# Exponentials one query tile earlier in ScalarE's queue, and the probability remainder ahead of the other VectorE work of its step, in a causal attention block on Trainium2

## The chip, the core and the metric

The program runs on one core of a Trainium2 chip. Its engines each work through their own queue in order and hand work to one another by semaphores: TensorE (PE, matmuls; PEld is its weight load), VectorE (DVE), ScalarE (ACT), GpSimd (POOL) and the DMA queue of SyncE (SP). The metric is the device time of one launch in microseconds (us), lower is better.

## The reference, cut to what matters

```python
h = layernorm(x) * (1 + ca) + sa                    # x: 2 x 1024 x 256
q, k, v = h @ W_Q + b_Q, h @ W_K + b_K, h @ W_V + b_V   # 16 heads of 128
scores = einsum('bqhe,bkhe->bhqk', q, k) / sqrt(128)
scores = where(causal, scores, -100000.0)
attn = softmax(scores)                              # over keys
z = einsum('bkhe,bhqk->bqhe', v, attn)
x = x + ga * (einsum('bqhe,hed->bqd', z, W_O) + b_O)
h = layernorm(x) * (1 + cb) + sb
x = x + gb * mixture_of_experts(h)                  # 8 experts, top 2, rank 128
```

Nothing of the last two lines is touched. All of it is wanted at nearly float32 precision, so each matmul operand is split into a rounded part ("hi") and the remainder ("lo"), and each product is three matmuls.

## The kernel before

The work has three stages: `prepare` (0 to 26 us), `attend` (26 to 912 us) and `experts` (912 us to the end). Only `attend` changes.

`attend` goes through 8 pairs of heads; a pair has 4 **units** u = 0 to 3 (two batches by two heads), a unit has 8 **steps** q = 0 to 7, one for each tile of 128 queries. Pairs 1 to 6 are a hardware loop. Since the mask is causal, query tile q has q + 1 blocks of 128 keys, so its rows are 128 x 128(q+1) wide: a row of the profile with 128x1024 is tile 7, one with 128x128 is tile 0. I write "tile 0'" for tile 0 of the next unit.

A tile goes through these hands:

1. `score` (PE, into one of two `s_tile`s of PSUM by q % 2) waits for the exponential of the tile two before.
2. `maximum` (DVE): mask on the diagonal block (L1091), maximum of the rest (L1094), `neg_max` (L1098).
3. `exponential` (ACT, L987): reads the `s_tile` and `neg_max`, writes `probs` and the row sum.
4. `invert` (DVE, L1104): one over the row sum.
5. `half_hi` (POOL, L685 and L687): the probabilities rounded to fp16, and the scaled inverse.
6. `half_lo` (DVE, L1137): what the rounding left off. I call it the **remainder**.
7. two DMA transposes (SP, L647) into `pT`, and, for four tiles at a time, `attend_values` (PE, `z_bank`).

PE fills its time with **pieces** of other work, given by tables of (step, what, k). For an even unit:

```python
PIECES_EVEN = [(0, "wo", 0), (1, "wo", 1), (2, "proj", 0), (3, "proj", 1), (4, "z", 1), (5, "z", 0),
               (6, "wo", 2), (6, "proj", 2), (7, "proj", 3), (7, "wo", 3)]
```

An odd unit has "v" where this has "wo". `proj` projects queries and keys of the next unit, `v` the values of the next head pair or batch, `wo` is the output projection, `z` is probabilities times values. All pieces but `z` take turns in two banks, `p_bank` 0 and 1, in the order of the table, so a piece waits (`bank_free`) until the piece two before it has been emptied. `proj` and `z` results are emptied by two engines: ACT writes the hi part (`hi_projection` L996, `hi_z` L1012), then DVE the lo part (`lo_projection` L1122, `lo_z` L1145). `v` and `wo` results are emptied by ACT alone (`take_values` L1001, `take_projected` L1017). I call ACT's part the **take** and DVE's part the **eviction**; ACT and DVE meet a `z` piece one step later than PE issues it. `out_project` k = 2 (`wo` 2) also waits for `z_lo` of the `z` 1 piece.

The order on each engine is written out by a `pair` function that runs over the steps of `schedule`:

- PE, step q: `score(q + 2)`, then the pieces.
- ACT, step q: `exponential(q + 1)`, then the takes.
- DVE, step q: `maximum(q + 2)`, `invert(q + 1)`, then the evictions, then `half_lo(q)`. In step (2, 2), after the eviction, it also computes the next pair's value scale (`bound`), and in the last pair it does gates and statistics after `half_lo`.
- POOL, step q: `half_hi(q + 1)`, then parts of the value split, the weight split and sums.

`probs` and `halves` have four slots each, and `exponential` waits until the remainder four tiles before is done.

Of the kernel before, what the change touches and what calls it, by code (L numbers as in the profile page):

```python
# [69 lines left out]
def pieces_of(first, last, u):  # L70
    if last and u == UNITS - 1:
        return numbered(PIECES_END)
    if first and u == 0:
        return numbered(PIECES_START)
    return numbered(PIECES[u % 2])

def wait(eng, sem, value):

    if isinstance(value, int) and value <= 0:  # L80
        return
    eng.wait_ge(sem, value)
# [388 lines left out]
def attend(nc, sb, sem, g):  # L471
# [10 lines left out]
    AHEAD, SLOTS = 2, 4  # L482
    with ExitStack() as scope:
# [44 lines left out]
        def tiles_to(i, u, q):  # L528
            return UNITS * QT * i + QT * u + q + 1
# [20 lines left out]
        def after(i, u, q, n):  # L550

            t = QT * u + q + n
            return i + t // (UNITS * QT), t // QT % UNITS, t % QT
# [7 lines left out]
        def target(i, u, what, k):  # L561

            if what == "z":
                return (i, u) if k == 0 else before_unit(i, u)
            if what == "proj":
                return next_unit(i, u)
            if what == "v":
                return (i, 1) if u == 1 else (i + 1, 0)
            if what in ("h1", "h2", "router"):
                return (0, 0)  # L570
            return {0: (i - 1, 1), 2: (i, 0), 3: (i, 1)}[u]
# [22 lines left out]
        def schedule(first, last, late=True):  # L594

            for u in range(UNITS):
                for q in range(QT):
                    pieces = [(n, what, k) for n, (at, what, k) in pieces_of(first, last, u) if at + (late and what == "z") == q]
                    left = QT * (UNITS - u) - q - 1 if last else QT  # L600
                    yield u, q, pieces, left >= AHEAD, left >= 1

        def bank_of(n, k):
            return z_bank[k] if n is None else p_bank[n % 2]
# [20 lines left out]
        with nc.Block() as block:  # L625
# [52 lines left out]
            def _(pool):  # L678
# [46 lines left out]

                def pair(i, first, last):
                    for u, q, _, _, more in schedule(first, last):
                        if (u, q) == (1, 0):

# [249 lines left out]
            def _(act):  # L979
                act_spare = (S["mask_ready"], [act.alloc_register(f"act_until_{n}") for n in range(2)])  # L980
                def exponential(i, u, q):
                    s = q % SLOTS
                    w = (q + 1) * P
                    wait(act, S["max_ready"], tiles_to(i, u, q))
                    bi, bu, bq = after(i, u, q, -SLOTS)
                    wait(act, S["half_lo"], tiles_to(bi, bu, bq))
                    nc.scalar.activation(probs[s][:, 0:w], s_tiles[q % 2][:, 0:w], ACT.Exp, bias=neg_max[:, s:s + 1],  # L987
                                         scale=SCALE, accum_out=row_sum[:, s:s + 1]).then_inc(S["exp_done"], 1)
# [10 lines left out]
                def take_values(bank, i, b, k):  # L999
                    wait_apart(act, act_spare, (S["v_psum"], v_to(i, b, k)), (S["v_lo"], v_to(i, b, k) - 2))  # L1000
                    nc.scalar.activation(v_out[k % 2], bank[:, :], ACT.Copy, scale=v_scale[:, bass.ds(i, 1)]).then_inc(S["v_out"], 1)  # L1001

                def square_values(i):
                    wait_apart(act, act_spare, (S["raw_qkv_in"], 16 * (i + 1)), (S["norm_psum"], i))
                    nc.scalar.activation(squares[:, :, :].rearrange("p c n -> p (c n)"), raw_qkv[:, 2, :],
                                         ACT.Square).then_inc(S["wv_squares"], 1)
# [32 lines left out]
                TAKE = {"proj": hi_projection, "v": take_values, "z": hi_z, "h1": hi_h1, "h2": hi_h2, "wo": take_projected}  # L1039

                def pair(i, first, last):
                    for u, q, pieces, _, more in schedule(first, last):
                        if more:
                            exponential(*after(i, u, q, 1))
                        if first and (u, q) == (1, 0):
                            act.wait_ge(S["h1_lo"], NORM1_BANKS - EARLY)
                        if last and (u, q) == FIRST_UP_AT:
                            act.wait_ge(g["wa_in"], 16)
                            nc.scalar.activation(w_a_first[0], raw[:, 0:FIRST * KC * RANK], ACT.Copy).then_inc(S["first_up_hi"], 1)
                        if last and (u, q) in SQUARE_AT:  # L1050

                            n = SQUARE_AT.index((u, q))
                            act.wait_ge(S["h2_full"], KC * (n + 1))
                            act.wait_ge(S["res_ready"], 4)
                            nc.scalar.activation(square[n], full[n], ACT.Square).then_inc(S["squared"], 1)
                        for n, what, k in pieces:
                            if what in TAKE and not (what == "wo" and last and u == UNITS - 1):
                                TAKE[what](bank_of(n, k), *target(i, u, what, k), k)
                        if not last and (u, q) == (2, 1):
                            square_values(i)  # L1060
# [3 lines left out]
                    hi_h1(z_bank[k], 0, 0, EARLY + k)  # L1064
                for k in range(2):
                    take_values(p_bank[k % 2], 0, 0, k)
                exponential(0, 0, 0)
                for k in range(2, 4):
                    hi_projection(p_bank[k % 2], 0, 0, k)
                for k in range(2, 4):  # L1070
# [10 lines left out]
            def _(dve):  # L1081
# [3 lines left out]
                def maximum(i, u, q):  # L1085
                    s = q % SLOTS
                    t = s_tiles[q % 2]
                    n = tiles_to(i, u, q)
                    wait_apart(dve, dve_spare, (S["scores"], n))
                    diag = t[:, q * P:(q + 1) * P]  # L1090
                    v.tensor_tensor_reduce(out=diag, in0=diag, in1=mask[:, :], scale=1.0, scalar=-3e38, op0=ALU.add,  # L1091
                                           op1=ALU.max, accum_out=m_diag[:, s:s + 1]).then_inc(S["partial_max"], 1)
                    if q:
                        v.tensor_reduce(out=m_rest[:, s:s + 1], in_=t[:, 0:q * P], axis=AX.X,  # L1094
                                        op=ALU.max).then_inc(S["partial_max"], 1)
                    wait(dve, S["partial_max"], (2 * QT - 1) * UNITS * i + (2 * QT - 1) * u + 2 * q + 1)
                    other = m_rest if q else m_diag
                    v.tensor_scalar(neg_max[:, s:s + 1], m_diag[:, s:s + 1], other[:, s:s + 1], -SCALE,  # L1098
                                    ALU.max, ALU.mult).then_inc(S["max_ready"], 1)

                def invert(i, u, q):
                    s = q % SLOTS
                    wait(dve, S["exp_done"], tiles_to(i, u, q))
                    v.reciprocal(inv_sum[:, s:s + 1], row_sum[:, s:s + 1]).then_inc(S["inv_ready"], 1)  # L1104
# [27 lines left out]
                def half_lo(i, u, q):  # L1132

                    s = q % SLOTS
                    wait(dve, S["half_hi"], tiles_to(i, u, q))
                    wait(dve, S["inv_scaled"], tiles_to(i, u, q))
                    v.scalar_tensor_tensor(out=halves[s][:, 1, 0:q + 1, :], in0=probs[s][:, 0:(q + 1) * P].rearrange("p (k n) -> p k n", n=P),  # L1137
                                           scalar=inv_scaled[:, s:s + 1], in1=halves[s][:, 0, 0:q + 1, :],
                                           op0=ALU.mult, op1=ALU.subtract).then_inc(S["half_lo"], 1)
# [90 lines left out]
                def pair(i, first, last):  # L1230
                    for u, q, pieces, ahead, more in schedule(first, last):
                        if ahead:
                            maximum(*after(i, u, q, AHEAD))
                        if more:
                            invert(*after(i, u, q, 1))
                        if first and (u, q) == (1, 0):
                            dve.wait_ge(S["h1_lo"], NORM1_BANKS - EARLY)
                        for n, what, k in pieces:
                            if what in TAKE and (what != "wo" or last and u == UNITS - 1):
                                TAKE[what](bank_of(n, k), *target(i, u, what, k), k)  # L1240
                        if not last and (u, q) == NORMS_AT:
                            bound(i)
                        half_lo(i, u, q)
                        if first and u == 0:
                            if q < 2:
                                center1(q)
                        if last:
                            towards_experts(u, q)
# [479 lines left out]
```

## Time and profile before

| | |
|---|---|
| median of 3 runs | 1035.39 us (1034.97 to 1035.54) |
| the profiled execution's own time | 1034.97 us |
| its span, first to last instruction | 1033.2 us |
| PE busy | 936.6 us, 91% |
| DVE busy | 809.6 us, 78% |
| POOL busy | 658.8 us, 64% |
| ACT busy | 481.6 us, 47% |

The span is cut into stages by the loops. In `attend` a pair of heads takes 104.4 us, again and again, so one pair read closely stands for six. Busy shares tell which engine is full; what a change of order is worth is read from the waits of PE and from the time order of ACT and DVE where PE's next piece hangs on them.

### The profile page before, as it was taken

The page shows a single profiled execution, that of the slowest core. Times are in us where ns is not written, and L with a number is a line of the kernel's source. Part 1 is how long each engine was busy: PE and PEld are TensorE (multiplying, and loading weights), DVE is VectorE, ACT ScalarE, POOL GpSimd, SP SyncE. Part 2 cuts the span into 40 slices and gives each one's busy share as a digit, 9 for nine tenths or more (in the row PEclk, how much of TensorE's full clock was granted, in tenths as well). Part 3 has the DMA queues.
Part 4 walks back from the last instruction along what each step waited for, and adds up shares of the span by engine and source line. Part 5 has one row for each costly group of instructions (what it writes and reads, how often), then busy time and mean ns, then how long its engine had stood idle before and what let it go on. Part 6 is the DMA issues. An engine that isn't in the chain of part 4 may idle for free. (4 is left out here: it accounts for less than half of the span.)

```text
span 1033.2 us, 20161 instructions
## 1 busy us (share of the span) xinstructions
PE 936.6 (91%) x5441; PEld 739.0 (72%) x5441; DVE 809.6 (78%) x2114; ACT 481.6 (47%) x953; POOL 658.8 (64%) x851
## 2 busy tenths in 40 slices
PE   5889898989999999999999999999999995888997
PEld 5677676767777677777777777777777674667886
DVE  7588786887788778877887788778879978677666
ACT  2465454544554455445554454445544443233432
POOL 2468675766676767676767676767676776244534
PEclk9899999999999999999999999999999997798999
DMA  5255455555544454445544554455445572420001
GB/s 174 58 89 96 89 132 89 95 91 97 127 93 90 91 129 96 89 87 128 101 84 87 128 101 85 89 128 99 87 86 102 133 134 55 77 72 1 22 21 41
DMA packets 322102, 94.80 MB, mean 92 GB/s; under 512 B 312433, under 2 KB 318705, under 8 KB 321905
## 3 DMA queue, kind: packets, MB, share of 16 engines
q1 hardware_dynamic: 322032, 94.08, 44.1%
q14 instruction: 51, 0.41, 0.1%
q8 instruction: 19, 0.31, 0.1%
HBM read 16.42 MB, written 2.10 MB: 18 GB/s over the span
## 5 line engine op out<-in xcount | busy, mean ns | idle before, releaser
L685 POOL TENSOR_SCALAR halves<-probs,inv_sum 128x128 f16<-128x128 f32 (+7 forms) x256 | 222.8, 870 | 256.2 <-issue 171.4
L1137 DVE SCALAR_TENSOR_TENSOR halves<-probs,inv_scaled,halves 128x128 f16<-128x128 f32 (+7 forms) x256 | 264.5, 1033 | 45.3 <-POOL inv_scaled L687 45.0
L987 ACT ACTIVATE probs<-s_tile,neg_max 128x128 f32<-128x128 f32 (+7 forms) x256 | 188.9, 738 | 200.1 <-DVE neg_max L1098 199.3
L1094 DVE TENSOR_REDUCE m_rest<-s_tile 128x1 f32<-128x128 f32 (+6 forms) x224 | 153.1, 684 | 0.0
L814 PE MATMUL s_tile<-k_hi,q_hi 128*128 128x512 f32 (+3 forms) x384 | 139.5, 363 | 13.7 <-ACT probs L987 13.2
L814 PE MATMUL z_bank<-pT,v_hi 128*128 128x512 f16 (+3 forms) x384 | 127.2, 331 | 23.1 <-DMA pT<-halves 22.0
L815 PE MATMUL s_tile<-k_lo,q_hi 128*128 128x512 f32 (+3 forms) x384 | 134.2, 349 | 0.0
L816 PE MATMUL s_tile<-k_hi,q_lo 128*128 128x512 f32 (+3 forms) x384 | 133.5, 348 | 0.0
L815 PE MATMUL z_bank<-pT,v_hi 128*128 128x512 f16 (+3 forms) x384 | 126.7, 330 | 0.0
L816 PE MATMUL z_bank<-pT,v_lo 128*128 128x512 f16 (+3 forms) x384 | 123.3, 330 | 0.0
L814 PE MATMUL p_bank<-h_hi,w_qkv_hi 128*128 128x512 f32 x256 | 104.2, 407 | 15.0 <-POOL w_qkv_lo L718 10.0
L1091 DVE CUSTOM_DVE_ANT_0 s_tile<-s_tile,mask 128x128 f32<-128x128 f32 x256 | 74.6, 291 | 53.9 <-PE s_tile L816 52.5
L815 PE MATMUL p_bank<-h_lo,w_qkv_hi 128*128 128x512 f32 x256 | 101.5, 397 | 0.0
L816 PE MATMUL p_bank<-h_hi,w_qkv_lo 128*128 128x512 f32 x256 | 100.9, 394 | 0.0
L814 PEld LDWEIGHTS s_tile<-k_hi,q_hi 128*128 128x128 f32 x384 | 73.6, 192 | 31.5 <-ACT probs L987 21.8
L695 POOL TENSOR_TENSOR acc<-acc,projected 128x512 f32<-128x512 f32 x60 | 92.8, 1546 | 0.0
L814 PEld LDWEIGHTS z_bank<-pT,v_hi 128*128 128x128 f16 x384 | 37.8, 98 | 67.5 <-issue 40.4
L814 PE MATMUL p_bank<-w_o_hi,z_hi 128*128 128x256 f32 x256 | 77.5, 303 | 9.1 <-DVE z_lo L1145 4.7
L687 POOL TENSOR_SCALAR inv_scaled<-inv_sum 128x1 f32<-128x1 f32 x256 | 84.9, 332 | 0.0
L703 POOL TENSOR_TENSOR v_lo<-x_first,v_hi 128x512 f16<-128x512 f32 x64 | 78.1, 1220 | 5.5
L815 PEld LDWEIGHTS s_tile<-k_lo,q_hi 128*128 128x128 f32 x384 | 73.9, 193 | 8.5
L816 PEld LDWEIGHTS s_tile<-k_hi,q_lo 128*128 128x128 f32 x384 | 73.4, 191 | 8.5
(228 smaller groups left out, 2264.2 us busy)
## 6 DMA issues: line engine op xcount, KB each, us to landing
pT<-halves SPq DMA_TRANSPOSE x512, 2.6
raw<-in_wqkv SPq DMA_DIRECT2D x7, 768.0 KB, 4.9
raw<-in_wo SPq DMA_DIRECT2D x8, 256.0 KB, 2.9
out<-acc SPq DMA_DIRECT2D x3, 512.0 KB, 3.0
acc<-in_x SPq DMA_DIRECT2D x2, 512.0 KB, 4.9
wm<-in_wmod SPq DMA_DIRECT2D x1, 1024.0 KB, 9.0
acc<-in_x SPq DMA_DIRECT2D x1, 1024.0 KB, 11.2
raw<-in_wa SPq DMA_DIRECT2D x1, 1024.0 KB, 5.3
```

The costliest lines, as they stand in the source:

```text
L685: pool.tensor_scalar(halves[s][:, 0, 0:q + 1, :], probs[s][:, 0:(q + 1) * P].rearrange("p (k n) -> p k n", n=P), inv_sum[:, s:s + 1], P_SC ...
L687: pool.tensor_scalar(inv_scaled[:, s:s + 1], inv_sum[:, s:s + 1], P_SCALE, None, ALU.mult).then_inc(S["inv_scaled"], 1)
L695: pool.tensor_tensor(dst, dst, projected[k % 2][:, :], ALU.add).then_inc(S["wo_added"], 1)
L703: pool.tensor_tensor(lo, v_out[k % 2], hi, ALU.subtract).then_inc(S["v_lo"], 1)
L814: mm(dst, a[0], b[0], start=start, stop=False)
L815: mm(dst, a[0], b[1], start=False, stop=False)
L816: return mm(dst, a[1], b[0], start=False, stop=stop)
L987: nc.scalar.activation(probs[s][:, 0:w], s_tiles[q % 2][:, 0:w], ACT.Exp, bias=neg_max[:, s:s + 1], scale=SCALE, accum_out=row_sum[:, s:s ...
L1091: v.tensor_tensor_reduce(out=diag, in0=diag, in1=mask[:, :], scale=1.0, scalar=-3e38, op0=ALU.add, op1=ALU.max, accum_out=m_diag[:, s:s + ...
L1094: v.tensor_reduce(out=m_rest[:, s:s + 1], in_=t[:, 0:q * P], axis=AX.X, op=ALU.max).then_inc(S["partial_max"], 1)
L1137: v.scalar_tensor_tensor(out=halves[s][:, 1, 0:q + 1, :], in0=probs[s][:, 0:(q + 1) * P].rearrange("p (k n) -> p k n", n=P), scalar=inv_sc ...
```

## The change

Three things are written in another order; no instruction is added or removed.

- ACT issues in step q the exponential of tile q + 2, not q + 1, still ahead of the takes of step q. Two exponentials, not one, stand ahead of the first step.
- DVE issues the remainder of tile q right after `maximum(q + 2)` and `invert(q + 1)`, ahead of the step's evictions and `bound`.
- PE, POOL and SP keep their order.

```diff
@@ act: pair
-                    for u, q, pieces, _, more in schedule(first, last):
-                        if more:
-                            exponential(*after(i, u, q, 1))
+                    for u, q, pieces, ahead, _ in schedule(first, last):
+                        if ahead:
+                            exponential(*after(i, u, q, AHEAD))
@@ act: ahead of the first pair
-                exponential(0, 0, 0)
+                for q in range(AHEAD):
+                    exponential(0, 0, q)
@@ dve: pair
                         if first and (u, q) == (1, 0):
                             dve.wait_ge(S["h1_lo"], NORM1_BANKS - EARLY)
+                        half_lo(i, u, q)
                         for n, what, k in pieces:
                             if what in TAKE and (what != "wo" or last and u == UNITS - 1):
                                 TAKE[what](bank_of(n, k), *target(i, u, what, k), k)
                         if not last and (u, q) == NORMS_AT:
                             bound(i)
-                        half_lo(i, u, q)
```

ScalarE's queue at the end of an odd unit, steps 4 to 7, before (128x896 is the exponential of tile 6, `x_first` the take of a `v` piece):

```order
L987 ACTIVATE probs,row_sum<-s_tile,neg_max 128x896
L1012 ACTIVATE z_hi<-z_bank,biases 128x512
L987 ACTIVATE probs,row_sum<-s_tile,neg_max 128x1024
L1012 ACTIVATE z_hi<-z_bank,biases 128x512
L1001 ACTIVATE x_first<-p_bank,v_scale 128x512
L996 ACTIVATE k_hi<-p_bank,biases 128x512
L987 ACTIVATE probs,row_sum<-s_tile,neg_max 128x128
L996 ACTIVATE q_hi<-p_bank,biases 128x512
```

and the same place now:

```order
L987 ACTIVATE probs,row_sum<-s_tile,neg_max 128x896
L987 ACTIVATE probs,row_sum<-s_tile,neg_max 128x1024
L1012 ACTIVATE z_hi<-z_bank,biases 128x512
L987 ACTIVATE probs,row_sum<-s_tile,neg_max 128x128
L1012 ACTIVATE z_hi<-z_bank,biases 128x512
L1001 ACTIVATE x_first<-p_bank,v_scale 128x512
L996 ACTIVATE k_hi<-p_bank,biases 128x512
L987 ACTIVATE probs,row_sum<-s_tile,neg_max 128x256
L996 ACTIVATE q_hi<-p_bank,biases 128x512
```

The take of `z` 1 now stands behind the exponential of tile 7, the takes of `z` 0, of the `v` piece and of the keys behind that of tile 0', and the take of the queries behind that of tile 1'.

VectorE's queue in step 6 (evictions of `z` 0 and of the keys, remainder of tile 6), before:

```order
L1104 RECIPROCAL inv_sum<-row_sum 128x1
L82 ISA
L1145 ISA
L1145 SCALAR_TENSOR_TENSOR z_lo<-z_bank,biases,z_hi 128x512
L82 REGISTER_ALU
L1122 SCALAR_TENSOR_TENSOR k_lo<-p_bank,biases,k_hi 128x512
L1137 SCALAR_TENSOR_TENSOR halves<-probs,inv_scaled,halves 128x896
```

and now (the line numbers of this kernel are one higher):

```order
L1105 RECIPROCAL inv_sum<-row_sum 128x1
L1138 SCALAR_TENSOR_TENSOR halves<-probs,inv_scaled,halves 128x896
L82 ISA
L1146 ISA
L1146 SCALAR_TENSOR_TENSOR z_lo<-z_bank,biases,z_hi 128x512
L82 REGISTER_ALU
L1123 SCALAR_TENSOR_TENSOR k_lo<-p_bank,biases,k_hi 128x512
```

The remainder moved from behind the two evictions to in front of them; `maximum` of the next step follows the key eviction directly.

## Rows read from the trace of the kernel before

**Rows 1.** Stretches: us, busy of PE, PEld, DVE, ACT, POOL, granted clock, DMA.
```profile
158.00:168.00 10.00, 6.76 (x37) 4.30 (x36) 5.67 (x13) 3.50 (x6) 3.46 (x4) 0.83 0.49 98
400.00:430.00 30.00, 28.03 (x174) 22.14 (x172) 26.97 (x71) 15.26 (x31) 19.95 (x27) 1.00 0.47 93
```

**Rows 2.** PE's waits over the span: us in total, times, longest.
```profile
PE z_bank L814 <- DMA pT<-halves: 22.0, 14, 3.2
PE s_tile L814 <- ACT probs L987: 13.2, 12, 3.0
PE p_bank L814 <- POOL w_qkv_lo L718: 10.0, 7, 1.5
```

**Rows 3.** ACT's longest wait over the span, same columns.
```profile
ACT probs L987 <- DVE neg_max L1098: 199.3, 129, 4.7
```

**Rows 4.** ACT, time order, end of unit 3: start us, us, instruction, idle before.
```profile
451.90 0.68 ACT L1012 ACTIVATE z_hi<-z_bank,biases 128x512 fp32r<-128x512 f32 x1
454.55 1.12 ACT L987 ACTIVATE probs<-s_tile,neg_max 128x1024 f32<-128x1024 f32 x1 [1.96 <-DVE neg_max L1098]
...
455.65 0.68 ACT L1012 ACTIVATE z_hi<-z_bank,biases 128x512 fp32r<-128x512 f32 x1
456.38 0.69 ACT L1001 ACTIVATE x_first<-p_bank,v_scale 128x512 f32<-128x512 f32 x1
457.77 0.69 ACT L996 ACTIVATE k_hi<-p_bank,biases 128x512 fp32r<-128x512 f32 x1 [0.70 <-PE p_bank L816]
458.35 0.36 ACT L987 ACTIVATE probs<-s_tile,neg_max 128x128 f32<-128x128 f32 x1
458.60 0.20 ACT L987 ACTIVATION_READ_ACCUMULATOR probs<-s_tile,neg_max 128x1 f32 x1
```

**Rows 5.** DVE, time order, the same stretch.
```profile
452.96 0.30 DVE L1091 CUSTOM_DVE_ANT_0 s_tile<-s_tile,mask 128x128 f32<-128x128 f32 x1 [1.24 <-PE s_tile L816]
...
454.50 0.73 DVE L1145 SCALAR_TENSOR_TENSOR z_lo<-z_bank,biases,z_hi 128x512 fp32r<-128x512 f32 x1
455.15 1.41 DVE L1137 SCALAR_TENSOR_TENSOR halves<-probs,inv_scaled,halves 128x768 f16<-128x768 f32 x1
456.48 0.29 DVE L1091 CUSTOM_DVE_ANT_0 s_tile<-s_tile,mask 128x128 f32<-128x128 f32 x1
...
456.86 0.21 DVE L1098 TENSOR_SCALAR neg_max<-m_diag 128x1 f32<-128x1 f32 x1
...
458.49 0.75 DVE L1122 SCALAR_TENSOR_TENSOR k_lo<-p_bank,biases,k_hi 128x512 fp32r<-128x512 f32 x1 [0.70 <-ACT k_hi L996]
...
460.75 0.21 DVE L1098 TENSOR_SCALAR neg_max<-m_diag,m_rest 128x1 f32<-128x1 f32 x1
```

**Rows 6.** PE, time order, first matmuls of single pieces, units 2 to 0'.
```profile
435.27 0.39 PE L814 MATMUL p_bank<-w_qkv_hi,h_hi 128*128 128x256 f32 x1 [0.22 <-DVE q_lo L1122]
...
452.66 0.39 PE L814 MATMUL z_bank<-pT,v_hi 128*128 128x512 f16 x1
...
454.63 0.33 PE L814 MATMUL p_bank<-w_qkv_hi,h_hi 128*128 128x256 f32 x1
...
457.86 0.40 PE L814 MATMUL p_bank<-h_hi,w_qkv_hi 128*128 128x512 f32 x1
...
461.83 0.38 PE L814 MATMUL p_bank<-w_o_hi,z_hi 128*128 128x256 f32 x1 [0.32 <-DVE q_lo L1122]
...
466.57 0.50 PE L814 MATMUL s_tile<-k_hi,q_hi 128*128 128x512 f32 x1 [0.92 <-ACT probs L987]
...
481.11 0.39 PE L814 MATMUL p_bank<-w_o_hi,z_hi 128*128 128x256 f32 x1 [0.23 <-DVE z_lo L1145]
```

**Rows 7.** DVE, time order, query eviction and maximum of tile 7 in unit 2.
```profile
415.89 0.74 DVE L1122 SCALAR_TENSOR_TENSOR q_lo<-p_bank,biases,q_hi 128x512 fp32r<-128x512 f32 x1
...
425.48 0.29 DVE L1091 CUSTOM_DVE_ANT_0 s_tile<-s_tile,mask 128x128 f32<-128x128 f32 x1
```

**Rows 8.** ACT, time order, exponential of tile 4 in unit 2.
```profile
415.94 0.80 ACT L987 ACTIVATE probs<-s_tile,neg_max 128x640 f32<-128x640 f32 x1 [0.32 <-DVE neg_max L1098]
```

## The prediction

> **What bounds the kernel now.** I read the shares first (table above): PE is busy 91% of the span, in the middle of `attend` 28.03 of 30 us [rows 1], so PE's order sets the pace and what counts is what makes PE wait. PE's waits over the span come next: the transposes of a `z` 0 piece (22.0 us in 14 waits), exponentials (13.2 in 12), the weight split on POOL (10.0 in 7) [rows 2]. These are what an earlier exponential or an earlier remainder could give back. Then ACT: its longest wait, 199.3 us in 129 waits, is an exponential waiting for `neg_max` [rows 3]. So half of the 256 exponentials already start the moment their maximum is there: ACT, which has little to do, is ahead of DVE, and takes are done while it would otherwise wait. That is the fact on which this prediction turns. Last I read ACT, DVE and PE in time order at the end of a unit [rows 4 to 6], where the chain between the three engines is tightest.
>
> What the reader is to see there: `maximum(7)` starts at 452.96, as soon as `score(7)` is done [rows 5]. PE has just started `z` 0 at 452.66 [rows 6]. The take of `z` 1 ran at 451.90, before the exponential of tile 7 at 454.55; the takes of `z` 0 and of the `v` piece follow at 455.65 and 456.38 and end by 457.07 [rows 4]. PE's third projection (`proj` 3), which needs the bank of that `v` piece, starts at 457.86, 0.8 us later [rows 6]. PE has 0.8 us of slack against ACT there, no more.
>
> **The change, odd unit (u = 1, 3).** No instruction is added, so I follow the new order from 452.96 with durations read from the same rows.
>
> - Step 5. `neg_max` of tile 7 is out at 454.51 and its exponential starts at 454.55 as now: its place cannot be earlier, since `maximum(7)` waits for PE. The take of `z` 1, done at 451.90 now, stands behind it: 455.65 (1.10 later, as the take does now) to 456.33. The remainder of tile 5 fills that time on DVE from 454.50 (1.33 us, [rows 5]). `z_lo` then starts at 456.36, not 454.50, and with 0.65 us for it `maximum(0')` starts at 457.01, not 456.48.
> - Step 6. `neg_max(0')` comes 0.59 later (456.48 to 456.86 plus 0.21), so the exponential of tile 0' starts at 457.63 and takes 0.45 (0.25 to the accumulator read, 0.20 for it). Now the take of `z` 0 can start: 458.08; the `v` take 0.7 later, 458.78 to 459.47. PE's `proj` 3 starts at 459.55, not 457.86: **1.7 us late**. The take of the keys runs 459.38 to 460.07, `k_lo` from 460.1, `maximum(1')` 0.65 later, 460.75. The remainder of tile 6 and `z_lo` (some 1.1 and 0.65) fit in beside the takes.
> - Step 7. `neg_max(1')` is out 0.74 later (`k_lo` 458.49, 0.67 and 1.06 us of work behind it, 460.75 plus 0.21 [rows 5]), so the exponential of tile 1' starts at 461.5, takes some 0.56, the take of the queries runs 462.06 to 462.75, `q_lo` 462.78 to 463.51, and the first piece of the next unit, now at 461.83 [rows 6], starts at 463.65: **+1.8 us**.
>
> From there to the next `z` 0 PE has some 16 us of its own work (435.27 to 452.66 [rows 6], less a wait of 1.42), in which its partners come to wait for PE again, so the loss is not made up, and it comes once in each unit. Odd unit: +1.8 us.
>
> **Unit 0.** `wo` 2 has to wait for `z_lo`, which it does a little now (0.23 us [rows 6]). `z_lo` ends at 457.09 in the times above, so the piece starts at 457.2, where PE was ready at 454.63. The take of the keys comes 3.14 us behind that piece's start (454.63 to 457.77 [rows 4, 6]): 460.37, not 459.38, 1.0 later than in an odd unit, and the rest of the chain with it. +1.8 +1.0 -0.23 = 2.6. Against it: in unit 0 PE waits 0.92 for the exponential of tile 2 [rows 6], because DVE loses some time at the loop's end. That exponential moves ahead of a take and PE arrives later: gone. Unit 0: **+1.65**.
>
> **Unit 2.** Here DVE is behind because of `bound`. In step 2 the query take, now ahead of the exponential of tile 4, comes behind it: 415.94 + 0.80 [rows 8], and 0.69 for the take, so `q_lo` starts at 417.45, not 415.89 [rows 7]: +1.55. In step 3 the key take waits likewise for the exponential of tile 5; DVE does the remainder meanwhile and stands some 0.3 more. `maximum(7)` starts at 427.35, not 425.48. From it the chain above takes 10.7 us (452.96 to 463.65) plus 1.0 as in an even unit: 439.0, not 435.27 [rows 6]. **+3.75**. It swallows the `z` 0 wait of this unit: the remainder of tile 3 starts about 0.4 later, so `z` 0 too, but nothing waits for it.
>
> **Unit 3.** +1.8, but PE reaches the piece that waits 1.42 us for the weight split (10.0 us in 7 waits [rows 2]) later than POOL is shifted, so that wait goes: **+0.4**.
>
> **Sum.** 1.65 + 1.8 + 3.75 + 0.4 = 7.6 us for a pair, which now takes 104.4. The first and the last pair have one unit each with other pieces, in which I count nothing: 7.5 pairs, 57 us. The profiled execution took 1034.97, the median is 1035.39, 0.4 above it: 1092 us. Bounds: below, unit 2 like unit 0 without its wait (2.6, since `bound` may be caught up) and the rest of the 13.2 us on exponentials (some 6) gone as well: 6.45 x 7.5 - 6 = 42 us, 1077; above, none of the waits given back (2.6 + 1.8 + 3.75 + 1.8 = 9.95): 75 us, 1110.
>
> **What hides the other edits.** The remainder ahead of the evictions costs POOL and SP nothing: tiles go to them sooner or at the same time. It meets `half_hi(q + 1)` on POOL more often, but in steps 5 and 6 DVE has some 0.5 us left over before the take that it then waits for. 
>
> **Rivals.**
>
> *Clock.* In the stretch where PE waited 3.2 us for transposes [rows 2] the granted clock was 0.83, which means that a third of it ran at 1.2 and not 2.4 GHz; where it waited 1.67 it was 1.00 [rows 1]. In unit 2 the new wait at `wo` 2 is about 3.0 us, in unit 0 2.6. If 3.3 us behind it (a third of ten) go at half speed, PE does 1.7 us less in them, and its pieces there stand on the chain: 1.7 a pair for unit 2 alone, 3.4 with unit 0, 13 to 25 us, 1105 to 1117. The Trainium skill (TensorE: Matmul & The Clock Gate, "HAM oscillation — how this bites in real kernels") tells of kernels that pay this in every turn of a loop; the row at 158 agrees for one place, none shows it turn by turn.
>
> *Ahead, the other side.* The remainder first fills what DVE waits for `k_hi` (0.70 at 458.49 [rows 5]), DVE gets ahead of PE, transposes land earlier and exponentials are never late: the 22.0, the 13.2 and most of the 10.0 us of rows 2 go, 990 to 1005. This decides only if `neg_max(7)` and `neg_max(0')` are there before the takes behind them are due. `maximum(7)` waits 1.24 us for PE [rows 5], so DVE is already ahead there and being further ahead gives nothing. I see no way round that.
>
> *No effect.* ACT's exponentials wait for `neg_max` anyway, so their order is empty, and the banks' slack covers the takes: 1035 +- 2. Against it stand 0.8 us of slack and 2.4 us put in front of the `v` take (456.38 to 458.78).
>
> **How the numbers follow.** The chain without clock loss 0.60 (1070 to 1110, likeliest 1092; 7 us below the lower bound are left for slack that I did not see), with it 0.27 (1105 to 1117), ahead 0.08, no effect 0.05. The range 1066 to 1115 leaves out the last two and a few hundredths at the top: it holds about 0.8. A measurement of this kernel can tell 0.2%, 2 us, from no change: faster 0.08, same 0.05, slower 0.87.
>
> **What would show it.** Right: PE's waits in `proj` 3 and in the first piece of a unit on takes and `q_lo` grow from near nothing to 1.7 and 0.7 us in every unit; a wait of `wo` 2 on `z_lo` of some 2.6 us in units 0 and 2; DVE waiting for `z_hi` in step 5; PE's waits on `probs` shrink; a pair takes 112 us. Wrong: a pair below 106 us, or `proj` 3 starting within 5.5 us of `z` 0, as in rows 6.

## The result, and the profile after

The changed kernel takes **1093.98 us** (median of four runs, 1088.71 to 1094.58) where the kernel before takes 1035.18 on the same chip (1034.32 to 1035.54): a ratio of **1.0558**, with the interval 1.0525 to 1.0591 (ratios are taken from all runs of both kernels, not from the medians). The profiled execution took 1094.12 us, with a span of 1092.3 against 1033.2. Of the 59.1 us that the span is longer, 6.6 lie in the first pair, 44.8 in pairs 1 to 6, 5.1 in the last pair and 2.6 in the experts behind it. A pair in the steady part takes 112.63 us instead of 104.4 (from one unit 0's first `wo` piece to the next one's).

PE's waits over the span, us in total, times and longest, answer to [rows 2]. The lines are numbered one higher than before in DVE's part.

```profile
PE p_bank L814 <- DVE z_lo L1146: 43.6, 16, 3.1
PE p_bank L814 <- ACT x_first L1001: 22.3, 16, 4.0
PE p_bank L814 <- DVE q_lo L1123: 14.0, 29, 2.4
...
PE s_tile L814 <- ACT probs L987: 6.3, 9, 3.0
```

All three waits of [rows 2] have shrunk: transposes from 22.0 to 4.9 us, exponentials from 13.2 to 6.3, and the weight split is gone from the list. In their place stand waits on takes: on `z_lo` (the `wo` 2 piece in nearly every even unit), on `x_first` (`proj` 3 in odd units) and on `q_lo` (a unit's first piece). The same views for the two engines that do the takes answer to [rows 3]:

```profile
ACT probs L987 <- DVE neg_max L1099: 449.3, 251, 8.1
```
```profile
DVE k_lo L1123 <- ACT k_hi L996: 70.0, 62, 4.1
...
DVE z_lo L1146 <- ACT z_hi L1012: 29.8, 32, 1.6
```

Now 251 of the 256 exponentials wait for their maximum, 129 did before, and while ACT stands there the takes queued behind it stand too. That is why DVE now waits for the upper halves: 70.0 us for `k_hi` (35.6 before), 29.8 for `z_hi` (4.3 before).

The end of an odd unit, as in [rows 4 to 6], ACT first: start us, us, instruction, idle before.

```profile
479.88 1.12 ACT L987 ACTIVATE probs<-s_tile,neg_max 128x1024 f32<-128x1024 f32 x1 [1.32 <-DVE neg_max L1099]
...
480.99 0.68 ACT L1012 ACTIVATE z_hi<-z_bank,biases 128x512 fp32r<-128x512 f32 x1
483.00 0.37 ACT L987 ACTIVATE probs<-s_tile,neg_max 128x128 f32<-128x128 f32 x1 [1.33 <-DVE neg_max L1099]
...
483.36 0.68 ACT L1012 ACTIVATE z_hi<-z_bank,biases 128x512 fp32r<-128x512 f32 x1
483.93 0.69 ACT L1001 ACTIVATE x_first<-p_bank,v_scale 128x512 f32<-128x512 f32 x1
...
486.67 0.47 ACT L987 ACTIVATE probs<-s_tile,neg_max 128x256 f32<-128x256 f32 x1 [1.48 <-DVE neg_max L1099]
```

DVE and POOL in the same stretch:

```profile
479.83 1.00 DVE L1138 SCALAR_TENSOR_TENSOR halves<-probs,inv_scaled,halves 128x768 f16<-128x768 f32 x1
481.70 0.75 DVE L1146 SCALAR_TENSOR_TENSOR z_lo<-z_bank,biases,z_hi 128x512 fp32r<-128x512 f32 x1 [0.87 <-ACT z_hi L1012]
...
485.23 0.75 DVE L1123 SCALAR_TENSOR_TENSOR k_lo<-p_bank,biases,k_hi 128x512 fp32r<-128x512 f32 x1 [0.41 <-ACT k_hi L996]
```
```profile
480.07 1.64 POOL L685 TENSOR_SCALAR halves<-probs,inv_sum 128x896 f16<-128x896 f32 x1 [0.84 <-issue]
```

And PE: the start of unit 2, `wo` 2 in it, the start of unit 3, and of unit 3 its `z` 0, its `proj` 3 and the piece that follows it in the next unit:

```profile
431.54 0.38 PE L814 MATMUL p_bank<-w_o_hi,z_hi 128*128 128x256 f32 x1 [0.46 <-DVE q_lo L1123]
...
453.21 0.36 PE L814 MATMUL p_bank<-w_o_hi,z_hi 128*128 128x256 f32 x1 [3.09 <-DVE z_lo L1146]
...
461.93 0.39 PE L814 MATMUL p_bank<-w_qkv_hi,h_hi 128*128 128x256 f32 x1 [0.40 <-DVE q_lo L1123]
...
477.99 0.39 PE L814 MATMUL z_bank<-pT,v_hi 128*128 128x512 f16 x1
...
484.67 0.50 PE L814 MATMUL p_bank<-h_hi,w_qkv_hi 128*128 128x512 f32 x1 [1.31 <-ACT x_first L1001]
...
488.75 0.38 PE L814 MATMUL p_bank<-w_o_hi,z_hi 128*128 128x256 f32 x1 [0.46 <-DVE q_lo L1123]
```

The take of `z` 1 now stands behind the exponential of tile 7 (480.99, right at its end), the take of `z` 0 behind that of tile 0' (483.36), and the `v` take behind it ends at 484.62; `proj` 3 starts at 484.67, 6.68 us after `z` 0, where it was 5.20 before [rows 6]. This is the chain that the prediction drew.

The last view is the granted clock. Four units of a pair (the columns are those of [rows 1]), then the stretch behind the wait at `wo` 2 in unit 0:

```profile
376.00:405.42 29.42, 26.06 (x144) 20.43 (x144) 19.81 (x54) 12.79 (x26) 16.93 (x23) 0.94 0.55 117
405.42:431.54 26.12, 24.34 (x144) 19.08 (x145) 20.20 (x56) 12.68 (x26) 18.89 (x25) 1.00 0.46 90
431.54:461.93 30.39, 26.21 (x147) 20.53 (x147) 22.39 (x60) 13.41 (x27) 18.64 (x25) 0.94 0.40 78
461.93:488.75 26.82, 24.85 (x144) 19.08 (x145) 20.06 (x53) 12.67 (x26) 20.76 (x27) 1.00 0.45 88
```
```profile
396.70:400.10 3.40, 3.39 (x15) 3.26 (x16) 2.30 (x6) 1.42 (x4) 2.06 (x2) 0.54 0.71 131
```

From 227 to 847 us each of the twelve even units has one such fall, to 1.2 GHz for about 3.4 us (6.8 in the first), right behind the wait at `wo` 2. In all 102 us of the span run at the lower level, 54 before, and before there was no fall between 167 us and the last pair. The rival "clock", put at 0.27, came true as a mechanism.

Unit lengths in the steady part, from the first matmul of one unit to that of the next, of the two kernels and of the experiments (us):

| | u 0 | u 1 | u 2 | u 3 | pair |
|---|---|---|---|---|---|
| before | 26.47 | 24.69 | 26.67 | 26.56 | 104.4 |
| after | 29.3 | 26.12 | 30.39 | 26.82 | 112.6 |
| remainder ahead alone | 26.35 | 24.65 | 27.0 | 25.4 | 103.4 |
| exponentials ahead alone | 30.4 | 28.3 | 30.8 | 30.3 | 119.8 |
| after, PE kept busy at `wo` 2 | 28.0 | 26.1 | 28.9 | 26.8 | 109.8 |
| after, `z` 1 taken before exponential 7 | 26.8 | 25.15 | 28.0 | 25.9 | 105.9 |
| best: remainder ahead, not in steps 5 and 7, `bound` later | 25.5 | 24.2 | 25.6 | 25.6 | 100.9 |

### The profile page after: what moved, and what is told of

The parts are those of the page before. It is cut to its first block and busy times, and to the rows that moved or that the text cites. A ratio compares the mean times of both kernels' runs of the same rounds, so it can differ in the third digit from the quotient of the medians.

```text
span 1092.3 us, 20163 instructions
## 1 busy us (share of the span) xinstructions
PE 954.4 (87%) x5441; PEld 758.9 (69%) x5441; DVE 796.7 (73%) x2114; ACT 476.7 (44%) x953; POOL 679.2 (62%) x851
## 5 line engine op out<-in xcount | busy, mean ns | idle before, releaser
L685 POOL TENSOR_SCALAR halves<-probs,inv_sum 128x128 f16<-128x128 f32 (+7 forms) x256 | 301.7, 1178 | 296.9 <-issue 207.0
L1138 DVE SCALAR_TENSOR_TENSOR halves<-probs,inv_scaled,halves 128x128 f16<-128x128 f32 (+7 forms) x256 | 246.4, 963 | 24.2 <-POOL inv_scaled L687 23.8
L814 PE MATMUL p_bank<-h_hi,w_qkv_hi 128*128 128x512 f32 x256 | 110.2, 431 | 31.7 <-ACT x_first L1001 22.3
L814 PE MATMUL p_bank<-w_o_hi,z_hi 128*128 128x256 f32 x256 | 81.1, 317 | 51.4 <-DVE z_lo L1146 43.6
L815 PE MATMUL p_bank<-h_lo,w_qkv_hi 128*128 128x512 f32 x256 | 105.2, 411 | 0.0
L816 PE MATMUL p_bank<-h_hi,w_qkv_lo 128*128 128x512 f32 x256 | 104.7, 409 | 0.0
L1123 DVE SCALAR_TENSOR_TENSOR k_lo<-p_bank,biases,k_hi 128x512 fp32r<-128x512 f32 x64 | 48.0, 751 | 70.0 <-ACT k_hi L996 70.0
L814 PEld LDWEIGHTS p_bank<-w_o_hi,z_hi 128*128 128x128 f32 x256 | 53.1, 207 | 62.2 <-issue 40.8
L814 PEld LDWEIGHTS p_bank<-h_hi,w_qkv_hi 128*128 128x128 f32 x256 | 51.8, 202 | 43.2 <-ACT x_first L1001 25.5
L814 PE MATMUL p_bank<-w_qkv_hi,h_hi 128*128 128x256 f32 x256 | 74.9, 293 | 5.7 <-DVE q_lo L1123 5.4
```

The costliest lines, as they stand in the source:

```text
L685: pool.tensor_scalar(halves[s][:, 0, 0:q + 1, :], probs[s][:, 0:(q + 1) * P].rearrange("p (k n) -> p k n", n=P), inv_sum[:, s:s + 1], P_SC ...
L814: mm(dst, a[0], b[0], start=start, stop=False)
L815: mm(dst, a[0], b[1], start=False, stop=False)
L816: return mm(dst, a[1], b[0], start=False, stop=stop)
L1123: v.scalar_tensor_tensor(out=dst[1][:, :], in0=bank[:, :], scalar=bias_of(kind, i, u % 2), in1=dst[0][:, :].bitcast(F32), op0=ALU.add, op1 ...
```

## The experiments

Eight kernels ran, in two groups of four, each beside the kernel before on the same chip: 1031.62 us (seven runs) in the first group, 1032.27 in the second. The changed kernel ran on a third chip, where the kernel before takes 1035.18. So a difference between it and an experiment is uncertain by some 3 us; differences within a group do not have this offset. "The chain" is the theory of the prediction, in the expectations "theory T".

### The two halves apart

Only ScalarE's part. The remainder stays behind the evictions:

```diff
-                    for u, q, pieces, _, more in schedule(first, last):
-                        if more:
-                            exponential(*after(i, u, q, 1))
+                    for u, q, pieces, ahead, _ in schedule(first, last):
+                        if ahead:
+                            exponential(*after(i, u, q, AHEAD))
...
-                exponential(0, 0, 0)
+                for q in range(AHEAD):
+                    exponential(0, 0, q)
```

> Only the ScalarE part of the change: exponential of tile q + 2 ahead of the takes of step q, the remainder behind the evictions as in the kernel before. Theory T (the loss comes from the takes of steps 5 to 7, which now stand behind exponentials whose maximum waits for PE and DVE): the loss stays and grows, since DVE now waits for a late take first and does the remainder of tiles 5 and 6 (1.3 and 1.1 us) only afterwards, on the chain: some 2.4 us a unit more than with both parts, 32 units, 1150 to 1180. Theory R (the loss comes from evictions standing behind the remainder): the loss goes, 1030 to 1040.

It took 1161.84 us, a ratio of 1.1241 (1.1198 to 1.1283): inside the interval that the chain gives, and 68 us more than both parts together. DVE's waits point to the reason (72 us for `k_hi` too):

```profile
DVE z_lo L1146 <- ACT z_hi L1012: 94.6, 63, 4.2
DVE q_lo L1123 <- ACT q_hi L996: 88.5, 64, 3.3
```

Without the remainder in front of them these waits are empty, and the remainder comes behind each, so the halves reach the transposes later: PE's wait for transposes is 63.6 us in 32 waits.

Only VectorE's part:

```diff
                         if first and (u, q) == (1, 0):
                             dve.wait_ge(S["h1_lo"], NORM1_BANKS - EARLY)
+                        half_lo(i, u, q)
                         for n, what, k in pieces:
...
-                        half_lo(i, u, q)
```

> Only the VectorE part: the remainder ahead of the evictions, exponentials as in the kernel before. Theory T: the takes are as early as before, k_lo comes 0.4 us and q_lo 0.5 us later at the end of a unit, against which some waits for transposes go: 1035 to 1053, likeliest 1043. Theory R: all of the loss, 1090.

It took 1020.18 us (1018.8 to 1022.0), a ratio of 0.9882 (0.9848 to 0.9916): 1.2% **faster**, a small gain but clear of the noise, where I expected a loss or nothing. PE's waits:

```profile
PE p_bank L814 <- DVE z_lo L1145: 22.0, 17, 1.9
PE p_bank L814 <- DVE q_lo L1122: 12.1, 30, 0.9
...
PE s_tile L814 <- ACT probs L987: 5.8, 4, 3.4
PE z_bank L814 <- DMA pT<-halves: 5.6, 8, 0.8
```

A wait on `z_lo` at `wo` 2 has come, which the expectation did not name (22.0 us, 4.7 before), and `q_lo` costs 4.6 us more than before (7.5). But transposes give back 16.4 us, exponentials 7.4, and the weight split all of its 10.0 [rows 2]: in unit 3 `proj` 0, which waited for it, starts 4.92 us into the unit and not 6.23. The halves leave for their transposes before the evictions of the step, and DVE stands idle less for POOL's scaled inverse (`inv_scaled`: 45.0 us before, 25.8 here). So the two parts of the change have opposite signs: -11.4 us and, on top of it, +74 (+70 if each kernel is counted from the kernel before on its own chip).

### Where the exponentials hurt

Both parts of the change, but the exponentials run ahead only in some steps:

```diff
+        EARLY_AT = (0, 1, 2, 3, 4)
...
-                    for u, q, pieces, ahead, _ in schedule(first, last):
-                        if ahead:
+                    for u, q, pieces, ahead, more in schedule(first, last):
+                        if q - 1 not in EARLY_AT and (q or 7 not in EARLY_AT) and more:
+                            exponential(*after(i, u, q, 1))
+                        if q in EARLY_AT and ahead:
                             exponential(*after(i, u, q, AHEAD))
...
-                for q in range(AHEAD):
-                    exponential(0, 0, q)
+                exponential(0, 0, 0)
```

> Both parts, but the exponential goes ahead only in steps 0 to 4; in steps 5 to 7 ScalarE has the old order. Theory T says the loss sits in steps 5, 6 and 7 alone, except that around `bound` in unit 2 the query and key takes of steps 2 and 3 still wait (1.5 to 2 us a pair, 8 pairs): 1045 to 1060, and the wait of PE in `proj` 3 on the take of the value piece is gone. If it is the early exponential anywhere that costs, with the loss spread over the steps: 1075 or more.

1043.99 us, a ratio of 1.0110 (1.0077 to 1.0142), 1 us below the interval expected: 24 over the remainder alone. In pairs 1 to 6 three of the four units are as in that kernel; the loss there, some 15 of the 24 us, is all in unit 2 (29.5 against 27.0), where the clock falls: the piece behind `wo` 2 comes 2.7 us after it and not 1.5. The rest lies ahead of these pairs and behind them.

With `EARLY_AT = (5, 6, 7)`, and both exponentials ahead of the first step as in the change:

> Both parts, but the exponential goes ahead only in steps 5 to 7. Theory T: nearly the whole loss, 1078 to 1092 (less than 1094 by the 1.5 us of unit 2). If the loss is spread over the steps: 1060.

1071.22 us (1066.95 to 1081.0), a ratio of 1.0385 (1.0311 to 1.0458): 51 over the remainder alone, and below the 1078 that I expected at least. The two pieces, 24 and 51, add up to 75, the whole to 70 to 74: the places add up nearly as if they did not touch each other, and two thirds of the loss lie where the prediction followed the rows. This kernel also prices a clock fall: its units 0 without one take 27.9 us, those with one 29.4.

### Is it the clock?

In front of the wait at `wo` 2 twenty matmuls of 256 columns were added to the changed kernel; what they write is overwritten:

```diff
                 def out_project(bank, i, b, k, in_loop=True):
...
+                    if k == 2 and in_loop:
+                        for _ in range(20):
+                            mm(bank[:, 0:DM], ones_r[:, :], h_hi[:, 0, 0:DM], start=True, stop=True)
...
-                    out_project(p_bank[(k + 1) % 2], PAIRS - 1, 1, k)
+                    out_project(p_bank[(k + 1) % 2], PAIRS - 1, 1, k, False)
```

> The changed kernel with 20 extra matmuls of 256 columns (2.4 us) that TensorE does where it would stand and wait for z_lo ahead of `wo` 2 of each even unit; their result is overwritten. In the changed kernel the granted clock fell to half for 3.4 us in 14 of those places, and in the run with the early exponential in steps 5 to 7 only, units 0 with a fall took 29.4 us and those without 27.9. Clock theory: the falls behind this wait go and with them 1.3 to 1.5 us in each of 14 to 16 units: 1070 to 1077. Rival: those matmuls stand beside ScalarE's and VectorE's chain and the clock costs nothing: 1092 to 1095. If the extra work itself costs: above 1095.

1077.54 us (1074.9 to 1079.36), a ratio of 1.0448 (1.0413 to 1.0482). PE does *more* and the kernel is **16.4 us faster** than the changed one. The same place, behind `wo` 2 of unit 0, now at full clock:

```profile
394.05:397.45 3.40, 3.40 (x22) 3.14 (x23) 2.29 (x6) 1.96 (x5) 2.06 (x2) 1.00 0.71 133
```

55 us of the span run at the lower clock, nearly as few as before the change (54), and no unit of the steady part has a fall. The odd units keep their length (26.1 and 26.8, table), the even ones lose 1.3 and 1.5. So the falls are a consequence of the wait. They are worth 16 us, or 13.5 if each kernel is counted from the kernel before on its own chip (58.8 and 45.3 us over it); what is left, 45 us, is not the clock's. In the profiled execution of the changed kernel the falls behind `wo` 2 are twelve, not the 14 of the expectation.

### Is it the take of `z` 1 behind exponential 7?

`EARLY_AT = (0, 1, 2, 3, 4, 6, 7)`: only in step 5 does the exponential stay behind the takes.

> The changed kernel, but in step 5 ScalarE takes `z` 1 before the exponential of tile 7; steps 0 to 4, 6 and 7 as in the change. Theory T: z_lo of `z` 1 is early again (only the remainder of tile 5 ahead of it, 1.0 to 1.3 us), so the wait of `wo` 2 falls from 3 us to 1.5, the clock falls of unit 0 go, maximum(0') comes 0.5 us earlier; the takes of step 6 still stand behind the exponential of tile 0'. Odd units still 1.0 to 1.4 us longer than before, even units 1.5 to 2.5 less than in the changed kernel: 1058 to 1072. If the place of exponential 7 ahead of the take did not matter: 1094.

1052.91 us (1048.82 to 1059.23), a ratio of 1.0223 (1.0176 to 1.0271): 41 us less than the changed kernel for one exponential out of eight moved back, more than I expected. PE's waits:

```profile
PE p_bank L815 <- DVE z_lo L1149: 29.4, 17, 2.2
...
PE p_bank L815 <- ACT x_first L1002: 8.0, 16, 3.1
```

`proj` 3's wait falls from 22.3 us to 8.0, and `z_lo`'s from 43.6 to 29.4. The wait at `wo` 2 of unit 2 is 2.1 us instead of 3.1, and the profiled execution has no fall of the clock in the steady pairs. It is the fastest of the four (1048.82, mean clock 0.971); the slowest, 1059.23, has a mean clock of 0.963, which is some 17 us more at the lower level, so it had falls that this one did not have. Of two profiled executions without falls this one is 26 us shorter than that of the kernel with PE kept busy (1048.82 against 1074.90). So one step of the chain carries 26 of the 45 us that are not the clock's, and part of the clock's on top.

### A version that beats both

The remainder ahead costs something where an eviction is awaited at once: `z_lo` in step 5 and `q_lo` in step 7. So, from the kernel before:

```diff
+                        if q not in (5, 7):
+                            half_lo(i, u, q)
                         for n, what, k in pieces:
...
+                        if q in (5, 7):
+                            half_lo(i, u, q)
```

> The kernel before with the remainder ahead of the evictions in all steps but 5 and 7, exponentials as before. In the run with the VectorE part alone PE waited 22.0 us for z_lo of step 5 (17 waits) and 12.1 us for q_lo of step 7 (30 waits), both evictions standing behind a remainder. If these waits are worth what they read: 1020 less up to 30, 990 to 1005. If the remainder's later place in 5 and 7 only moves the wait (maximum(0') and the transposes of tile 7 later): 1015 to 1020.

1012.82 us (1008.66 to 1014.32), a ratio of 0.9809 (0.9769 to 0.9848), between the two intervals expected and in neither. The wait on `z_lo` falls from 22.0 to 6.4 us, but those on exponentials and on transposes come back halfway (12.2 and 11.6) and the weight split with 5.9. Then `bound` moved to the end of step 4 of unit 2 as well:

```diff
-                        if not last and (u, q) == NORMS_AT:
+                        if not last and (u, q) == (2, 4):
```

> As the one before it, and `bound` moved from step (2, 2) to the end of step (2, 4), where VectorE waits for PE. The wait of `z` 0 for transposes in unit 2 (0.7 us a pair with the VectorE part alone, 1.7 in the kernel before) goes, and the takes of steps 2 and 3 are no longer held up: 5 to 12 us less than lo_not57. If `bound` there makes maximum(7) of unit 2 late: no gain or a loss of up to 5.

**1007.06 us** (1004.34 to 1010.97), a ratio of 0.9771 (0.9736 to 0.9807). The medians differ by 5.8 us, inside the 5 to 12 expected, but the intervals of the two ratios overlap, and so do the runs (1010.97 against 1008.66). In the profiled executions unit 2 is shorter by 0.5 us in each steady pair (25.6 against 26.1), which makes 3 of the 5.8 us. Its waits:

```profile
PE p_bank L814 <- DVE z_lo L1145: 12.5, 10, 2.9
PE s_tile L814 <- ACT probs L987: 9.4, 11, 4.0
...
PE z_bank L814 <- DMA pT<-halves: 7.8, 9, 2.1
```

## Why the prediction held, and where it was off

The time came out 2 us from the forecast, and that it came so close is luck. The mechanism, takes and evictions held up behind an exponential that waits for its maximum, was right; but two terms that the forecast left out, the clock and the gain of the remainder, and one that it took too large, unit 2, offset each other. By steady pairs: forecast +7.6 a pair, from the chain alone. Measured +8.2, and it is made of three parts: the remainder ahead -1.0 (103.4 against 104.4), the exponentials' chain +6.4 (109.8 against 103.4, from the kernel with PE kept busy), the clock +2.8 (112.6 against 109.8).

**The chain, step by step: right.** Counted from the start of `z` 0 (452.66 in the rows before, 477.99 in those after), what was forecast for an odd unit and what came:

| | forecast | after |
|---|---|---|
| exponential 7 | 1.89 | 1.89 |
| take of `z` 1 | 2.99 | 3.00 |
| `z_lo` | 3.70 | 3.71 |
| exponential 0' | 4.97 | 5.01 |
| take of `z` 0 | 5.42 | 5.37 |
| `v` take | 6.12 | 5.94 |
| `proj` 3 | 6.89 | 6.68 |
| `k_lo` | 7.44 | 7.24 |
| exponential 1' | 8.84 | 8.68 |
| next unit's first piece | 10.99 | 10.76 |

The first piece is 1.6 us later than before (9.17), not 1.8: between two takes I counted 0.7 us, but they follow each other after 0.57 (483.36 to 483.93), since one begins before the one ahead has ended.

**Unit 3: right.** +0.26 against +0.4: the late first piece, less the wait for the weight split, which is gone as forecast. **Unit 1:** +1.43 against +1.8.

**Unit 0: the term was right, and something came on top.** Forecast +1.65; with PE kept busy +1.5 (28.0), with the fall of the clock +2.83 (from 26.47 to 29.3).

**Unit 2: the step of `bound` was mis-sized.** I had the maximum of tile 7 start 1.87 us later, since the query take comes behind the exponential of tile 4. DVE's row:

```profile
448.91 0.29 DVE L1092 CUSTOM_DVE_ANT_0 s_tile<-s_tile,mask 128x128 f32<-128x128 f32 x1
```

That is 17.37 us after the unit's first piece (431.54). Before it was 16.88 (425.48 [rows 7], the unit began at 408.60): +0.49. DVE made up most of the delay on the way. One piece of it is on record: `bound` takes 2.43 us from its first instruction to the end of its last (440.43 to 442.86) instead of 3.43 (416.54 to 419.97), since its last one, the scaling of the biases (L263), takes 0.23 us in every pair where it took 1.29 in each of pairs 1 to 6 before. Before, it started with an addition of POOL's and ended with it:

```profile
418.68 1.29 DVE L263 TENSOR_SCALAR biases<-biases,v_scale  x1 [0.18 <-DVE v_scale L261]
```
```profile
418.69 1.25 POOL L695 TENSOR_TENSOR acc<-acc,projected 128x512 f32<-128x512 f32 x1
```

Now that addition is over at 441.83, and L263 starts at 442.63. So part of the delay only took up the time of such a meeting. Without the clock's fall the unit is +2.2 (28.9), not +3.75; the fall made it up to +3.72. That the number for this unit is right is chance.

**What the remainder does: missed.** The prediction counted it as filling ACT's delays and costing nothing, and gave the waits of [rows 2] back only where it had followed them (0.92 in unit 0, 1.42 in unit 3). By itself it gains 11.4 us. The rival "ahead" named its mechanism, that transposes land earlier, and I rejected it because DVE is already ahead of PE at `maximum(7)`; by PE's waits the gain comes from elsewhere, from the halves that leave before the step's evictions. How much each of the waits given back is worth was not tried one by one.

**The clock: the rival's mechanism was real, its condition too cautious.** It was priced at 13 to 25 us and measured at 13.5 to 16.4. I gave it 0.27 and kept it out of the forecast, though the row at 158 [rows 1] showed a fall behind a wait of 3.2 us and the forecast itself made waits of 2.6 and 3.0 us. They came as 2.52 and 3.09, and both brought falls, twelve in a row. The Trainium skill (TensorE: Matmul & The Clock Gate, "HAM oscillation — how this bites in real kernels") describes this pattern, a kernel whose clock falls anew in every turn of its loop; the trace agrees, with its twelve falls in a row, though the page's example waits for DMA and this kernel for an eviction. With the clock in the sum and nothing else mended the forecast would have been too high, near 1108.

**What would show it.** Four signs came: `wo` 2 waits on `z_lo` (2.5 and 3.1), DVE waits for `z_hi` (29.8 us in 32 waits), PE's waits on `probs` shrink, and a pair takes 112.6 us. The fifth only by half: `proj` 3 waits in the odd units alone, 1.3 us in each of the steady ones and not 1.7, since in an even unit PE has just waited at `wo` 2; and a unit's first piece waits 0.4 to 0.5 us for `q_lo`, not 0.7.

**The meeting of POOL and DVE.** I took nothing for it, on the ground that DVE starts first. Here DVE's remainder starts at 479.83 and takes 1.00, POOL's first half starts at 480.07 and takes 1.64, where one of its size took 1.01 before:

```profile
454.74 1.01 POOL L685 TENSOR_SCALAR halves<-probs,inv_sum 128x896 f16<-128x896 f32 x1 [2.06 <-issue]
```

Now it ends 0.88 us after DVE is done, as if it had begun only then. Before, POOL came first, and there it was DVE's remainder that took longer (455.15, 1.41 us [rows 5], against 1.00 now). The sums over the span say the same: after, then before, a line of the groups each.

```profile
L685 POOL TENSOR_SCALAR halves<-probs,inv_sum 128x128 f16<-128x128 f32 (+7 forms) x256 | 301.7, 1178 | 296.9 <-issue 207.0
```
```profile
L685 POOL TENSOR_SCALAR halves<-probs,inv_sum 128x128 f16<-128x128 f32 (+7 forms) x256 | 222.8, 870 | 256.2 <-issue 171.4 <-DVE inv_sum L1104 84.2
```

79 us more on POOL for the same 256 instructions. It goes with the place of the remainder: the sum is 297.9 with the remainder ahead alone and 210.7 with the exponentials ahead alone. Meanwhile DVE's remainders became shorter (963 ns on average, 1033 before). POOL had room for it: no wait of PE on POOL's products is left in the list. The rule weighed in the prediction from the Trainium skill (SBUF — State Buffer, "SBUF: two separate sides"), that two such instructions lock each other out, fits these rows, and DVE was the one that came first.

## What to carry to other kernels

In a queue that runs strictly in order, an instruction placed early that waits for another engine makes everything behind it wait too, and it costs nothing only as long as nobody needs what stands behind it; ask of each work moved ahead of an eviction when its input is ready, not when it is wanted. Independent work whose input is there, or nearly (here the remainder, which in the kernel with it alone ahead waits 25.8 us in all for POOL's inverse), is the one to put in front, since it fills the waits that follow; the two halves of one change can have opposite signs, so run them apart. And where a new wait of the length seen here (2.1 us and more) appears on PE in each turn of a loop, look at the granted clock behind it before counting the wait alone.

## What the runs showed of the hardware that I had not expected

The length of a wait alone does not say whether the clock falls behind it. In the changed kernel, whose PE is busy 87% of the span, waits of 2.52 us (396.71) and 3.09 us brought it down to 1.2 GHz twelve times in a row; but the same piece had waited 3.13 and 2.52 us just before (117.9 and 171.8), and it did not fall. In the kernel with exponentials ahead in steps 0 to 4 the wait at `wo` 2 of unit 2 takes 2.1 us, and the clock fell behind it in every one of the six pairs from 221 to 750 us:

```profile
219.00:225.00 6.00, 4.32 (x18) 4.03 (x19) 3.81 (x8) 2.39 (x4) 3.89 (x4) 0.72 0.87 124
```

In the kernel with all but step 5 ahead the same piece waits as long (2.11 to 2.14 us), and behind none of these waits did it fall in the profiled execution. In the one with steps 5 to 7 ahead the wait of 2.51 us in unit 0 brought a fall in three of the six steady pairs, and that of 2.1 us in unit 2 in two. With the exponentials ahead alone PE waits 2.6 us for transposes in each steady pair, and one of the six brought a fall. Shorter waits (up to 1.7 us in the steady part of the kernel before) brought none. What decides is shown by no run. One fall costs 1.3 to 1.5 us, and matmuls that compute nothing of use, put in the place of the wait, take it away.
